# Both halves of the convolution ahead of the logits, and one residual tile of eight on ScalarE and GpSimd

**Trace summary.** How to read it: one execution, slowest core, us unless ns; L and a number is a source line. 1 busy time by engine, 2 the same in 40 slices (tenths; PEclk the granted TensorE clock), 3 DMA queues, 4 the chain that set the end, 5 groups by cost and what they waited for, 6 DMA issues and landing times.

```text
span 2941.4 us, 57488 instructions
## 1 busy us (share of the span) xinstructions
PE 2163.1 (74%) x16934; PEld 1844.8 (63%) x16934; DVE 2218.5 (75%) x8368; ACT 1601.7 (54%) x4490; POOL 1802.4 (61%) x5638
## 2 busy tenths in 40 slices
PE   7888888988888888898988889865453454544445
PEld 6777777777777777777777777743233444434445
DVE  6889999999999999999999999976332435434332
ACT  6777777777777777777777777622221122212212
POOL 5666777777777777777777777776503443324410
PEclk9999999999999999999999999987676767767767
DMA  4444444444444444444444444343569999999999
GB/s 152 144 142 134 148 132 151 140 142 148 133 151 135 146 144 137 151 135 147 143 138 149 135 149 138 136 136 108 180 210 366 380 401 379 403 393 383 400 390 410
DMA packets 211528, 605.99 MB, mean 206 GB/s; under 512 B 20240, under 2 KB 22608, under 8 KB 178320
## 3 DMA queue, kind: packets, MB, share of 16 engines
q1 hardware_dynamic: 181520, 442.90, 43.4%
q10 hardware_dynamic: 17408, 134.22, 11.1%
q0 software_dynamic: 12288, 25.19, 2.7%
HBM read 324.31 MB, written 277.94 MB: 205 GB/s over the span
## 4 chain that ended last, share of the span: by engine, by line
DVE 30%; DMA 21%; PE 19%; POOL 13%; ACT 9%; issue 7%; SPq 1%; DVEq 0%; POOLq 0%; ACTq 0%
DVE Y L629 8%; DMA Y<-row_scratch 7%; DVE st L636 6%; PE bank L888 6%; POOL z L374 6%; DVE st L621 6%; DMA out_dram<-Y 5%; PE bank L858 4%; ACT bank L496 3%; DVE cidx L653 3%; DVE cand L651 2%; DMA tok_scratch<-G,RU_all 2%; PE bank L850 2%; ACT zT L487 2%; DMA tok_scratch<-Y,RU_all 2%
## 5 line engine op out<-in xcount | busy, mean ns | idle before, releaser
L374 POOL TENSOR_SCALAR z<-Y,pr 128x128 f32<-128x128 f32 x2048 | 728.4, 375 | 26.5 <-POOL pr L367 0.2
L487 ACT ACTIVATE zT<-Y,pr 128x128 f32<-128x128 f32 x1984 | 653.6, 393 | 13.7 <-POOL pr L367 13.4
L629 DVE SCALAR_TENSOR_TENSOR Y<-bank,pr,Y 128x128 f32<-128x128 f32 x2048 | 572.2, 342 | 98.0 <-PE bank L850 93.1
L471 ACT ACTIVATE x2c<-bank 128x512 f32<-128x512 f32 x512 | 300.3, 587 | 478.7 <-PE bank L858 478.7
L1001 PE MATMUL bank<-ident,X 128*128 128x128 f32 x2048 | 297.3, 315 | 352.5 <-DVE Y L831 130.3
L850 PE MATMUL bank<-BT,X 128*128 128x128 f32 x4096 | 544.1, 277 | 0.3 <-DVE Y L629 0.3
L880 PE MATMUL bank<-zT 128*128 128x128 f32 x4096 | 505.8, 276 | 18.6 <-ACT zT L487 18.6
L1001 PEld LDWEIGHTS bank<-ident,X 128*128 128x128 f32 x2048 | 280.0, 166 | 369.9 <-DVE Y L831 134.0
L850 PEld LDWEIGHTS bank<-BT,X 128*128 128x128 f32 x4096 | 503.0, 194 | 0.7 <-DVE Y L629 0.5
L880 PEld LDWEIGHTS bank<-zT 128*128 128x128 f32 x4096 | 479.0, 192 | 25.9 <-ACT zT L487 25.8
L888 PE MATMUL bank<-x2c,gwT 128*64 128x512 f32 x1024 | 285.9, 630 | 267.7 <-ACT bank L496 266.6
(11 more groups left out here) (130 smaller groups left out, 2499.9 us busy)
## 6 DMA issues: line engine op xcount, KB each, us to landing
X<-in_x_dram SPq DMA_DIRECT2D x256, 512.0 KB, 4.2
tok_scratch<-Y SPq DMA_DIRECT2D x256, 512.0 KB, 4.0
X<-tok_scratch SPq DMA_DIRECT2D x64, 2048.0 KB, 17.7
out_dram<-Y ACTq DMA_DIRECT2D x64, 2048.0 KB, 12.3
X<-in_L_ffn_weight_dram SPq DMA_DIRECT2D x32, 1024.0 KB, 11.3
Y<-row_scratch SPq DMA_DIRECT2D x32, 128.0 KB, 28.4
G<-tok_scratch,RU_all POOLq DMA_INDIRECT x176, 2.6
eout_scratch<-Y SPq DMA_DIRECT2D x16, 64.0 KB, 8.2
```

What stands on the lines that cost most here:

```text
L374: ins = pool.tensor_scalar(z2[:, (2 * a + h) % 3, i % 4, :], Y[:, a % RY, i, :], pr[:, a % RP, 8 + i:9 + i], 1.0, ALU.mult, ALU.mult)
L487: ins = act.activation(zT[:, w % 2, 4 * h + i, :], Y[:, w % RY, 4 * h + i, :], ACT.Copy, scale=pr[:, t % RP, 4 * h + i:4 * h + i + 1])
L629: ins = dve.scalar_tensor_tensor(tile, bank[h][:, (i % 4) * 128:(i % 4 + 1) * 128], pr[:, (a - 18) % RP, i:i + 1], tile, ALU.mult, ALU.add)
```

**Old kernel.**

| | us |
|---|---|
| median of 3 runs | 2936.44 |
| lowest and highest run | 2934.73 and 2937.09 |
| profiled execution, its own time | 2943.3 |
| profiled execution, its span | 2941.4 |

**Computes.**

```python
def _L0_conv_ref(x, w):
    xf = x.reshape(B, C, N)
    gram = jnp.einsum('bcn,bdn->bcd', xf, xf) / N
    y = jnp.einsum('bcd,bdn->bcn', gram, xf)
    out = jnp.einsum('oc,bchw->bohw', w, y)

def _L0_ffn_ref(x, gate_w, gate_b, weight1, weight2):   # E, H, O, K = 64, 512, 128, 8
    logits = jnp.einsum('bsd,ed->bse', x, gate_w) + gate_b
    probs = jax.nn.softmax(logits, axis=1)               # over the tokens
    vals, idx = jax.lax.top_k(probs.transpose(0, 2, 1), K)
    ...
    gathered = jnp.take_along_axis(x, flat_idx[:, :, None], axis=1)
    pooled = jnp.einsum('bked,bke->bed', gathered, topv)
    ...                                                  # a small network per expert, with gelu
    outputs = outputs.at[jnp.arange(Bn)[:, None], flat_idx].add(weighted)

x = x + _L0_conv_ref(_ln_c(x), L0_conv_w)                # normalised over the channels
t = _to_tokens(x)                                        # pixels as rows, channels as columns
t = t + _L0_ffn_ref(_ln_t(t), ...)
x = _from_tokens(t, x)
```

**Modification.** TensorE issues both halves of the convolution of chunk t before the logits of chunk t-3; before, the second half came behind the first halves of the back-transpose and of the token transpose. VectorE adds the residual for seven of the eight tiles. For the eighth, ScalarE reads the convolution's result from PSUM, scales it and writes it to a new tile `part7`, and GpSimd adds that to Y. ScalarE does it behind its second copy of the tokens, GpSimd between its negated maximum and its second half of the scaling; in the first step of an image both do it somewhat later. The statistics of the second half, the store of the tokens and the next convolution into the bank wait for the new steps. A scratch tile shrinks, and its place is taken by another that is free then. In the diff, unchanged lines between the parts are left out.

```diff
--- before.py
+++ after.py
@@ -55,6 +55,7 @@
+        part7 = sb("part7", [128, C])
@@ -136,6 +137,8 @@
         x2T_ready = sem("x2T_ready")
+        part7_ready = sem("part7_ready")
+        tile7_ready = sem("tile7_ready")
@@ -256,6 +259,7 @@
                     sp.wait_ge(x2T_ready, 2 * t + 2)
+                    sp.wait_ge(tile7_ready, t + 1)
                     store_tok(t)
@@ -375,6 +379,10 @@
+            def add_part7(a):
+                pool.wait_ge(part7_ready, a + 1)
+                pool.tensor_tensor(Y[:, a % RY, 7, :], Y[:, a % RY, 7, :], part7[:, :], ALU.add).then_inc(tile7_ready, 1)
@@ -406,8 +414,12 @@
                     scale_x2(t - 1, 0)
                 if has_after(t - 3):
                     negate_max(t - 3)
+                if has_after(t) and t % NG:
+                    add_part7(t)
                 if has_after(t - 1):
                     scale_x2(t - 1, 1)
+                if has_after(t) and not t % NG:
+                    add_part7(t)
@@ -488,6 +500,13 @@
+            def scale_part7(a):
+
+                act.wait_ge(x2T_ready, 2 * a + 2)
+                act.wait_ge(tile7_ready, a)
+                act.activation(part7[:, :], bank[1][:, 384:512], ACT.Copy, scale=pr[:, (a - 18) % RP, 7:8]
+                               ).then_inc(part7_ready, 1)
@@ -520,8 +539,12 @@
                 if u < NCH:
                     copy_xT(u, 1)
+                if has_after(t) and t % NG:
+                    scale_part7(t)
                 if 0 <= t + GRAM + 1 < NCH:
                     norm_z(t + GRAM + 1, 0, (0, 1, 2, 3))
+                if has_after(t) and not t % NG:
+                    scale_part7(t)
                 if has_after(t - 3):
                     softmax_part(t - 3)
@@ -624,7 +647,7 @@
             def tokens(a, h):
 
                 dve.wait_ge(conv_done, 2 * a + h + 1)
-                for i in range(4 * h, 4 * h + 4):
+                for i in range(4 * h, 4 * h + 4 - h):
                     tile = Y[:, a % RY, i, :]
                     ins = dve.scalar_tensor_tensor(tile, bank[h][:, (i % 4) * 128:(i % 4 + 1) * 128],
                                                    pr[:, (a - 18) % RP, i:i + 1], tile, ALU.mult, ALU.add)
@@ -632,6 +655,8 @@
             def stats_x2(a, h):
                 dve.wait_ge(x2T_ready, 2 * a + h + 1)
+                if h == 1:
+                    dve.wait_ge(tile7_ready, a + 1)
                 for i in range(4 * h, 4 * h + 4):
                     ins = dve.bn_stats(st[:, a % 2, 8 + i, :], Y[:, a % RY, i, :])
                 return ins
@@ -682,7 +707,7 @@
             def pick(b, k0):
                 for k in range(k0, k0 + 2):
-                    settle(dve.scalar_tensor_tensor(junk[:, :], iota[:, :], posf[:, k:k + 1], rtab[:, :], ALU.is_equal, ALU.mult,
+                    settle(dve.scalar_tensor_tensor(ia[:, :], iota[:, :], posf[:, k:k + 1], rtab[:, :], ALU.is_equal, ALU.mult,
                                                     accum_out=R_all[:, b, k:k + 1]))
@@ -846,6 +871,8 @@
                 if a % NG == 0 and h == 0:
                     pe.wait_ge(bt_copied, a // NG + 1)
                 pe.wait_ge(x2T_ready, pos0(2 * (a - 1) + h + 1))
+                if h == 1:
+                    pe.wait_ge(part7_ready, a)
                 for i in range(4):
                     ins = pe.matmul(bank[h][:, i * 128:(i + 1) * 128], X[:, a % RX, h, i * 128:(i + 1) * 128], BT[:, :],
                                     start=True, stop=True)
@@ -908,6 +935,7 @@
                 late = t % NG == 0
                 if has_after(t) and not late:
                     conv(t, 0)
+                    conv(t, 1)
                 if has_after(t - 3):
                     logits(t - 3)
                 if has_after(a):
@@ -916,8 +944,6 @@
                 if u < NCH:
                     xT_tiles(u, 0)
-                if has_after(t) and not late:
-                    conv(t, 1)
                 if has_after(a):
                     x2_back(a, 1)
                 if u < NCH:
```

More of the change, by code:

```diff
@@ L72, in build @@
         rtab = sb("rtab", [128, NG * 8])
-        junk = sb("junk", [128, 128])
+        junk = sb("junk", [128, 12])
         st = sb("st", [128, 2, 24, 6])
```

**Forecast.** The prediction took a ring through GpSimd, ScalarE and TensorE, not VectorE, to bound the main loop. 28 us (ScalarE) plus 35 (GpSimd) less 19 (shorter waits for VectorE) gave 44 us slower, so 2980 us, range 2920 to 3020.

**After the run.** New time over old: 1.0182, so slower.

The kernel with the change took 2988.18 us (median of 4 runs, 2983.28 to 2991.21), the kernel before 2935.90 us beside it: a ratio of 1.0182, 95% interval 1.017 to 1.0194. It is 52 us slower.

A forecast was written before the change was run, and what follows sets the result against it.

The forecast's parts named there:

- The ring: Main loop's pace-setting cycle: negated maximum, exponential, logits, back-transpose, ScalarE's copies and seed, GpSimd's root and scaling, next maximum; no size.
- the strongest rival: Main loop: VectorE sets the pace after all, 71 us come off, 2865 us; chance of faster 0.22.
- The GpSimd term: Main loop, 128 steps with a gather: extra addition of 0.45 us, 0.38 staying, 0.27 beyond ScalarE's 0.11; 35 us slower.
- The ScalarE term: Ahead of the exponential, 256 steps: extra activation of 0.33 us, less 0.22 to spare, leaves 0.11; 28 us slower.
- VectorE's gain: Main loop: waits for VectorE, some 38 us in all, shrink; half counted, 19 us faster.

**Why the prediction was right, and where its terms were off.**

An interval below is the time from one exponential to the next; interval n of an image ends with the exponential in its step n, counted from 0. The gathers fall into the intervals 1 to 8. Lengths are means over the images of the profiled execution, and 14 of the 16 images have gathers in their steps.

**The main cause.** The change made the kernel 52 us slower (2988.2 against 2935.9 us), and the larger part is one operation: GpSimd's addition of 452 ns in the steps in which GpSimd also issues a gather of about 1.02 us. With VectorE doing the addition and all else as in the change, the kernel took 2952.2 us; with GpSimd adding only in the eight steps of an image that have a gather, 2984.8 us; only in the eight that have none, 2952.3 us. The same number of additions cost 33 us in one place and next to nothing in the other (0 to 3 us, by the run that it is compared with). That it is the gather and not the place in the image shows in the kernel with the change: its second image has the additions and no gathers yet, and the intervals 2 to 8 take 7.54 or 7.55 us each; in the third image, the first with gathers, they take 7.92 to 8.02.

**The ring, and VectorE off it.** The prediction said that the loop seldom waits for VectorE, though it is the busiest engine, and that a ring through GpSimd, ScalarE and TensorE sets its pace. That held, and the strongest rival, 2865 us if VectorE set the pace, fell. VectorE was busy for 851.50 us of the stretch from 1000 to 1900 us before and for 804.42 us after, and the time rose; in the intervals 12 to 15, where the moved work cost nothing elsewhere, the relief of VectorE gained nothing either (30.05 us before, 30.06 after). Letting VectorE start its residuals sooner, by TensorE's new order alone, left the time where it was (2938.4 against 2936.1 us), though it took VectorE's share of the chain that ended last from 30% to 3%. So VectorE's own chain was no longer than the ring, and where it became shorter the ring remained: the intervals 12 to 15 stayed at 30.02 us. VectorE had the highest busy share, 95% of the stretch (851.50/900). The Trainium skill, in "Perfetto Trace Analysis", section "Identifying the Most-Contended Engine", says to take the engine with the highest occupancy as the one to improve first; here the trace disagrees, since that engine was relieved and nothing was gained by it in those intervals. What gave the limit away was who waited for whom: the exponential waited for GpSimd in 111 steps of the stretch, GpSimd for VectorE's statistics in 15.

**The GpSimd term.** The prediction put the addition at 0.45 us, 0.38 of which would stay in steps with a gather. The 0.45 had no working behind it; the addition measured 0.452 us. The eight intervals with a gather became 3.04 us longer per image (63.68 - 60.64), but not all of that is the addition: with VectorE doing it they are still 0.47 us longer than before (61.11), most of it in interval 1 (7.87 against 7.56). GpSimd's addition accounts for 2.57 us (63.68 - 61.11), some 0.36 in each of the intervals 2 to 8 and next to nothing in interval 1 (7.90 against 7.87). Why it is hidden in the other steps shows in GpSimd's wait for the seed, ScalarE's first value of the inverse root. Two lines of the kernel before, first a step without a gather and then one with:

```profile
1046.66 0.22 POOL L362 TENSOR_TENSOR wk<-p 128x16 f32<-128x16 f32 x1 [1.82 <-ACT p L479]
...
1069.75 0.22 POOL L362 TENSOR_TENSOR wk<-p 128x16 f32<-128x16 f32 x1 [0.61 <-ACT p L479]
```

After the change this wait is 0.57 us in step after step with a gather; it is what the round trip through ScalarE's two operations takes when nothing else is in the way. Before, the first of the two steps had 1.25 us above that (1.82 - 0.57), which holds an addition; the second, with a gather, had 0.04. The wait that was 1.82 us is still 1.42 at the same place of an image after the change. The room is not the same in all steps without a gather: before, the median of this wait was 0.59 or 0.60 us in the intervals 1 to 9, 0.83 to 1.14 in 10 to 13, and 1.82 or more in 14, 15 and 0. The count was off: the first two images have no gathers in their steps, so it is 14 x 8 = 112 steps and not 128. The term then is 14 x 2.57 = 36 us, which is also what the runs say (2988.2 - 2952.2). The prediction had 35 (128 x 0.27) on top of 14 for ScalarE in the same steps: the size is right by luck, as it took too many steps at too little each.

**The ScalarE term missed.** The prediction let 0.11 us stay in every step for the new activation, 28 us in all: 0.33 us, which is ScalarE's busy time divided by its activations, less 0.22 to spare. In the steps without a gather nothing stayed: the intervals 12 to 15 sum to 30.06 us after and 30.05 before. With VectorE adding the tile, the intervals 2 to 8 sum to 53.24 us against 53.08 before, where the term would have put 0.77 more. The new activation lasts 0.363 us, but it overlaps with its neighbour. In a step without a gather, the kernel after:

```profile
1038.37 0.36 ACT L508 ACTIVATE part<-bank,pr 128x128 f32<-128x128 f32 x1
...
1038.62 1.27 ACT L499 ACTIVATE zT<-Y,pr 128x128 f32<-128x128 f32 x4
...
1039.61 0.19 POOL L357 TENSOR_SCALAR negm<-cand 128x1 f32<-128x1 f32 x1
...
1039.83 0.66 ACT L515 ACTIVATE bank<-bank,negm 128x512 f32<-128x512 f32 x1
```

The next activation starts 0.25 us after it, and that is all that ScalarE's stream loses. The 0.22 us for which ScalarE had waited for the negated maximum (24.7 us in 111 waits) takes up nearly all of it, and the exponential still starts right behind the negated maximum. That ScalarE had time to spare was read rightly; the cost was taken from the wrong number, the busy time per activation (0.33) instead of the distance to the next start (0.25).

What ScalarE's part does cost lies in a place that the prediction did not look at. In the first step of an image the scaling stands right ahead of the exponential and waits for VectorE's residuals:

```profile
1078.11 0.37 ACT L508 ACTIVATE part<-bank,pr 128x128 f32<-128x128 f32 x1 [0.36 <-DVE Y L652]
...
1078.38 0.65 ACT L515 ACTIVATE bank<-bank,negm 128x512 f32<-128x512 f32 x1
```

Interval 0 rose from 7.86 to 8.33 us, 0.47 per image, some 7 us. It did so in all the kernels in which ScalarE scales the tile (8.33 to 8.34) and not with TensorE's new order alone (7.84).

**VectorE's late steps.** The prediction counted 19 us of gain where VectorE had been late, half of what GpSimd had waited for it. The intervals 9 to 11 got 0.35 us per image shorter (24.04 - 23.69), 14 x 0.35 = 5 us: the term was right in sign and too large. The gain itself was there: with TensorE's new order alone these intervals lost 1.35 us per image (22.69), 19 us in all. In the change most of that was taken back. GpSimd's additions in the last eight steps took 0.33 to 0.55 us of it (23.70 with GpSimd adding in these steps only against 23.37 with none, 23.69 with all against 23.14 with the first eight only), a cost that the prediction held to be mostly hidden. The rest was not taken apart.

**The sum.** By the traces it is 7 us in interval 0, 43 in the intervals 1 to 8 (14 x 3.04), of which GpSimd's addition has 36, and 5 off in the intervals 9 to 11: 45 us, where the time from the first exponential to the last grew by 43.4 us (1992.1 - 1948.7). The prediction's 44 us came out so close because its errors cancelled: ScalarE's term was 21 us too large (28 for 7), VectorE's gain 14 too large (19 for 5), 7 us in the intervals 1 to 8 had no term at all, and GpSimd's was near (35 for 36). The timed runs differ by more than the traces, by 52 us and not 44. The profiled execution of before took 2943.3 us, 7 us more than the median of its timed runs (2935.9), while that of the change (2987.5) is near its median; so most of the 8 us is an execution of before that ran long, and in which steps it did cannot be told from one trace.

Of the 16 us that remain when GpSimd adds nothing, interval 0 explains 7 and interval 1 some 4 (14 x 0.31). Interval 1 grows with TensorE's new order alone too (8.27 against 7.56): there the logits of step 1 stand behind a late convolution. In the kernel with the change they began at 1079.68 us, though the exponential that they wait for was over at 1079.15. The rest of the 16 us was not taken apart.

**The slower engine.** The same addition took 452 ns on GpSimd and 326 ns on VectorE, a factor of 1.4 at this width. The Trainium skill, in "GPSIMD Engine Reference", section "4.1 Engine selection", sends elementwise additions to VectorE, with GpSimd about twice as slow for two operands and about at line rate for one; the trace agrees in direction. But that factor is not what made the loss, since in the intervals 12 to 15 the slower operation cost nothing (30.06 us against 30.05).

**What to carry to other kernels.**

Before moving work from the busiest engine to one that looks free, find the place in the cycle where it will land and the smallest wait that the receiving engine has there, step by step and not on average. GpSimd was 76% busy before, from 1000 to 1900 us (683.77/900), but almost none of its spare time lay in the eight steps of an image with a gather, and the addition ran in all sixteen. Price a short operation in a stream by the distance to the next start, neither by its own length nor by busy time per operation.

**What the runs showed of the hardware that was not expected.**

A 128-wide activation that reads PSUM lasts 363 ns in the trace and moves the next start of ScalarE by only 0.25 us (1038.37 to 1038.62). VectorE's addition of two tiles in SBUF took 326 ns on the mean (median 293, 270 to 504), nearly as long as the residual that scales and adds out of PSUM in one operation (341 ns in the same stretch).
